# Routed experts' weights held in SBUF and copied by GpSimd, instead of gathered from DRAM for each block

### What does this kernel compute?

```python
sh = _gelu(jnp.einsum('td,sdh->sth', xf, sW1) + sb1[:, None, :])
shared = (jnp.einsum('sth,shd->std', sh, sW2) + sb2[:, None, :]).mean(axis=0)
gates = xf @ rW + rb
topk_vals, topk_idx = jax.lax.top_k(gates, TOP_K)
topk_probs = jax.nn.softmax(topk_vals, axis=-1)
w = ...                                   # 2048 x 8, two entries per row
h = _gelu(jnp.einsum('td,edh->eth', xf, W1) + b1[:, None, :])
y = jnp.einsum('eth,ehd->etd', h, W2) + b2[:, None, :]
moe = jnp.einsum('te,etd->td', w, y)
return shared + moe                       # D 128, hidden 512
```

### What does the change do?

The eight experts' weights are loaded into one SBUF tile `wres`: seven while the first attention runs, the eighth, whose place attention still uses, after it. A block's first weights and its bias are copied by GpSimd from `wres` to a ring of four smaller buffers, at an offset that GpSimd loads into a register from the plan `wix`; TensorE loads the same offset and reads the second weights from `wres` in place. The bounds given to the register load are checked when the program runs. Row groups have five buffers, two of them (`xn`) filled ahead of attention's end. The shared weights no longer fit beside attention: they are loaded after it, and GpSimd scales the second of them after the first collects. The late rows are scattered from block 16 on instead of 20, and the collects are issued one per block instead of two.

```diff
-RW = 5
-HS = 3
+RW = 4
+HS, HX = 5, 2
-LATE_SPREAD = 20
-FIRST_COLLECT = BLOCKS[0][1] + RW + 2
+LATE_SPREAD = 16
+FIRST_COLLECT = BLOCKS[0][1] + RW + 1
...
+            def expert(e):
+
+                row_e = wres[:, WROW * e:WROW * (e + 1)]
+                load(row_e[:, 0:HID0], t["L0_ffn_W1"][e], w_loaded)
+                load(row_e[:, HID0:HID0 + KT0], t["L0_ffn_b1"][e].rearrange("(k p) -> p k", p=P), w_loaded)
+                load(row_e[:, HID0 + KT0:].rearrange("p (k d) -> p k d", k=KT0),
+                     t["L0_ffn_W2"][e].rearrange("(k p) d -> p k d", p=P), w_loaded)
...
+            for q in range(HX):
+                load_rows(q)
             sp.wait_ge(attended, 1)
-            for q in range(HS):
+            for e in range(EARLY, E0):
+                expert(e)
+            for q in range(HX, HS):
                 load_rows(q)
+            for e in range(SH0):
+                load(w10[:, e, :], t["L0_ffn_sW1"][e], shared_loaded)
+                load(w20[:, e, :, :], t["L0_ffn_sW2"][e].rearrange("(k p) d -> p k d", p=P), shared_loaded)
...
             def weights_of(b):
+
                 if b >= RW:
-                    pool.wait_ge(y0_psum, b - RW + 1)
-                g.indirect_dma_start(wring[:, b % RW, :], None, wcat, bass.IndirectOffsetOnAxis(ap=wix[:, b:b + 1], axis=0))\
-                 .then_inc(w_loaded[b % RW], 16)
+                    pool.wait_ge(h_act, KT0 * (b - RW + 1))
+                at = pool.value_load(wix[0:1, b:b + 1], min_val=0, max_val=(E0 - 1) * WROW)
+                g.tensor_copy(wring[:, b % RW, :], wres[:, bass.ds(at, HID0 + KT0)]).then_inc(w_copied, 1)
+
+            def fold_shared():
+
+                pool.wait_ge(shared_loaded, 16 * 2 * SH0)
+                w20v = w20[:].rearrange("p e k d -> p (e k) d")
+                link(g.tensor_tensor(w20v, w20v, rows[:, 0, 1, :].unsqueeze(1).to_broadcast([P, SH0 * KT0, D]), ALU.mult))
+                link(g.tensor_scalar(w20v, w20v, 1.0 / SH0, None, ALU.mult))
+                g.memset(marks[0:1, 3:4], 0.0).then_inc(gb_folded, 1)
...
+            pool.wait_ge(w_loaded, 16 * 3 * E0)
+            pool.wait_ge(attended, 1)
             for b in range(NBLK):
+                if b == BLOCKS[1][0]:
+                    pool.wait_ge(slots_ready, 2)
                 weights_of(b)
...
+                    collect(*first[b - FIRST_COLLECT])
+            for c, i in first[NBLK - FIRST_COLLECT:]:
+                collect(c, i)
+            fold_shared()
...
-                pe.wait_ge(w_loaded[b % RW], 16 * (b // RW + 1))
+                pe.wait_ge(w_copied, b + 1)
...
+                at = pe.value_load(wix[0:1, b:b + 1], min_val=0, max_val=(E0 - 1) * WROW)
                 for k in range(KT0):
                     last = mm(ps[:, 3 + b % 2, 0:P], hb[:, b % HB, P * k:P * (k + 1)],
-                              wring[:, b % RW, HID0 + D * k:HID0 + D * (k + 1)], start=(k == 0), stop=(k == KT0 - 1))
+                              wres[:, bass.ds(at + (HID0 + KT0 + D * k), D)], start=(k == 0), stop=(k == KT0 - 1))
```

More of the change, by code:

```diff
@@ L40 @@
 GROUP_OF = {b: q for q, (lo, hi) in enumerate(GROUPS) for b in range(lo, hi)}
-RW = 5
-HS = 3
+RW = 4
+HS, HX = 5, 2
 NPLAN = 4
-LATE_SPREAD = 20
-FIRST_COLLECT = BLOCKS[0][1] + RW + 2
+LOADS_AT = {}
+for _q in range(HS, len(GROUPS)):
+    _b = GROUPS[_q - HS][1] - 1
+    LOADS_AT.setdefault(_b if GROUPS[_q][0] < BLOCKS[0][1] else max(_b, 20), []).append(_q)
+EARLY = 7
+LATE_SPREAD = 16
+FIRST_COLLECT = BLOCKS[0][1] + RW + 1
 WROW = 2 * HID0 + KT0
-LD_FFN0 = 2 * SH0 + 5
+LD_FFN0 = 5
 SHARED_H = KT0 * NBLK
@@ L339, in adaln_two_layers @@
         with ExitStack() as s0:
-            hsb = sb("hsb", [P, HS, GB, D], scope=s0)
+            hsb = sb("hsb", [P, HS - HX, GB, D], scope=s0)
+            wring = sb("wring", [P, RW, HID0 + KT0], scope=s0)
             hTb = sb("hTb", [P, 2, CW], scope=s0)
@@ L359, in adaln_two_layers @@
         with ExitStack() as a0:
-            w10 = sb("w10", [P, SH0, HID0], scope=a0)
-            w20 = sb("w20", [P, SH0, KT0, D], scope=a0)
             b10 = sb("b10", [P, SH0, KT0], scope=a0)
             xall = sb("xall", [P, NT, D], scope=a0)
-            wring = sb("wring", [P, RW, WROW], scope=a0)
             zrow = sb("zrow", [P, D], scope=a0)
@@ L378, in adaln_two_layers @@
             wixf = sb("wixf", [P, BLOCKS[0][1]], scope=a0)
-            wix = sb("wix", [P, NBLK], U32, scope=a0)
+            wix = sb("wix", [P, NBLK], I32, scope=a0)
             b20 = sb("b20", [E0 + SH0, D], scope=a0)
@@ L392, in adaln_two_layers @@
             with ExitStack() as s0:
+                wearly = sb("wearly", [P, EARLY * WROW], scope=s0)
                 pr0 = sb("pr0", [P, RING, CW], scope=s0)
             with ExitStack() as s0:
-                hbuf0 = sb("hbuf0", [P, HB - 1, KT0, CW], scope=s0)
[L396 to L400, removed]
+                wres = sb("wres", [P, E0 * WROW], scope=s0)
+                hb = sb("hb", [P, HB, CW], scope=s0)
+                ysb = sb("ysb", [P, 4, D], scope=s0)
+                hbuf0c = sb("hbuf0c", [P, KT0, CW], scope=s0)
+                w10 = sb("w10", [P, SH0, HID0], scope=s0)
+                w20 = sb("w20", [P, SH0, KT0, D], scope=s0)
+            with ExitStack() as s0:
+                hbuf0 = sb("hbuf0", [P, HB - 1, KT0, CW], scope=s0)
+                wT0 = sb("wT0", [E0 + SH0, S], scope=s0)
             with ExitStack() as s0:
+                g_wearly = sb("g_wearly", [P, EARLY * WROW], scope=s0)
                 g_s = sb("g_s", [P, S], scope=s0)
@@ L444, in adaln_two_layers @@
         relrows = nc.dram_tensor("relrows", (3, H, TROW), F32, kind="Internal").ap()
-        wcat = nc.dram_tensor("wcat", (E0 * P, WROW), F32, kind="Internal").ap()
         hs = nc.dram_tensor("hs", (NBLK * P, D), F32, kind="Internal").ap()
@@ L515, in adaln_two_layers @@
         attended, late_psum, late_read = sem("attended"), sem("late_psum"), sem("late_read")
-        w_loaded = [sem(f"w_loaded{i}") for i in range(RW)]
+        w_loaded, w_copied, shared_loaded = sem("w_loaded"), sem("w_copied"), sem("shared_loaded")
         rows_loaded = [sem(f"rows_loaded{i}") for i in range(HS)]
@@ L621, in load_shared @@
             def load_shared():
-                for e in range(SH0):
-                    load(w10[:, e, :], t["L0_ffn_sW1"][e], ld_ffn0)
-                    load(w20[:, e, :, :], t["L0_ffn_sW2"][e].rearrange("(k p) d -> p k d", p=P), ld_ffn0)
                 load(b10[:], t["L0_ffn_sb1"].rearrange("e (k p) -> p e k", p=P), ld_ffn0)
@@ L657, in fast0 @@
                         load_layer1()
-                    elif b < 3 + E0:
-                        scratch_rows(b - 3)
-                    elif b == 3 + E0:
+                    elif b == 3:
                         scratch_zeros()
+                    elif b < 4 + EARLY:
+                        expert(b - 4)
             def general0():
@@ L665, in general0 @@
                 load_layer1()
-                for e in range(E0):
-                    scratch_rows(e)
                 scratch_zeros()
+                for e in range(EARLY):
+                    expert(e)
                 sp.wait_ge(tb_loaded, 32)
@@ L687, in load_rows @@
                     sp.wait_ge(turned_psum, q - HS + 1)
-                load(hsb[:, q % HS, 0:hi - lo, :], hs[P * lo:P * hi, :].rearrange("(b p) d -> p b d", p=P),
-                     rows_loaded[q % HS])
+                i = q % HS
+                load((xn[:, i, :, :] if i < HX else hsb[:, i - HX, :, :])[:, 0:hi - lo, :],
+                     hs[P * lo:P * hi, :].rearrange("(b p) d -> p b d", p=P), rows_loaded[i])
+            for q in range(HX):
+                load_rows(q)
             sp.wait_ge(attended, 1)
-            for q in range(HS):
+            for e in range(EARLY, E0):
+                expert(e)
+            for q in range(HX, HS):
                 load_rows(q)
+            for e in range(SH0):
+                load(w10[:, e, :], t["L0_ffn_sW1"][e], shared_loaded)
+                load(w20[:, e, :, :], t["L0_ffn_sW2"][e].rearrange("(k p) d -> p k d", p=P), shared_loaded)
             for b in range(NBLK):
@@ L696, in _ @@
                 sp.dma_start(ys[P * b:P * (b + 1), :], ysb[:, b % 4, :]).then_inc(ys_stored[b % 4], 16)
-                q = GROUP_OF[b]
-                if b + 1 == GROUPS[q][1] and q + HS < len(GROUPS):
-                    load_rows(q + HS)
+                for q in LOADS_AT.get(b, ()):
+                    load_rows(q)
             sp.wait_ge(x_summed, NC)
@@ L741, in weights_turned, with rows_of @@
         def weights_turned(c):
-            return wring[0:E0 + SH0, c // 2, CW * (c % 2):CW * (c % 2 + 1)]
+            return wT0[:, CW * c:CW * (c + 1)]
+        def rows_of(q, k):
+            i = q % HS
+            return xn[:, i, k, :] if i < HX else hsb[:, i - HX, k, :]
         def hidden_units(n):
-            return hbuf0c[:] if n % HB == HB - 1 else hbuf0[:, n % HB, :, :]
```

(22 more changed lines are left out.)

### What does the profiler show before the change?

The page is one execution under the profiler, slowest core; times in us unless marked ns, Lnnn a source line. Parts: engine busy times, 40 slices in busy tenths (PEclk is TensorE's granted clock), DMA queues, the critical chain, the costliest instruction groups (busy, mean ns, idle before and its releaser), DMA issues.

```text
span 1435.6 us, 21211 instructions
## 1 busy us (share of the span) xinstructions
PE 1246.8 (87%) x8430; PEld 463.9 (32%) x8435; DVE 603.3 (42%) x1515; ACT 1088.5 (76%) x1023; POOL 166.1 (12%) x175
## 2 busy tenths in 40 slices
PE   5699999999999996977987588899999999998885
PEld 4322222222222223976654222222222222222432
DVE  6555443345435423521344466624324323321457
ACT  2499998999999994544322177899999999998462
POOL 2232000000000530556220000000000000000120
PEclk9799999999999998999998679999999999999996
DMA  2122312111250231986000100000000000000000
GB/s 66 45 75 76 96 42 76 60 60 60 60 173 22 96 135 50 294 278 196 15 17 1 36 0 1 0 1 2 1 1 1 1 1 1 1 1 1 1 1 29
DMA packets 69360, 74.33 MB, mean 52 GB/s; under 512 B 14973, under 2 KB 60760, under 8 KB 69256
## 3 DMA queue, kind: packets, MB, share of 16 engines
q1 hardware_dynamic: 60584, 44.50, 10.2%
q0 software_dynamic: 8672, 28.41, 6.0%
HBM read 63.62 MB, written 13.48 MB: 54 GB/s over the span
## 4 chain that ended last, share of the span: by engine, by line
PE 57%; ACT 15%; issue 14%; DVE 13%; DMA 1%; SPq 0%; DVEq 0%; POOL 0%; ACTq 0%; POOLq 0%
PE ps L1389 19%; ACT sb_pr L1036 14%; PE ps L1369 12%; PE ps L1528 3%; PE ps L1536 3%; PE ps L1283 2%; PE ps L1560 2%; PE ps L1546 2%; DVE sb_pr L2069 2%; DVE sb_yb L1805 2%; PE ps L1666 1%; DVE sb_hib L1785 1%; DVE ps L2076 1%; PE ps L1291 1%; DVE sb_kst L1782 1%
## 5 line engine op out<-in xcount | busy, mean ns | idle before, releaser
L1036 ACT ACTIVATE sb_pr<-ps 128x1536 f32<-128x1536 f32 (+1 forms) x684 | 934.2, 1503 | 60.1 <-PE ps L1369 51.9
L1389 PE MATMUL ps<-sb_pr,sb_vh 128*9 128x512 f32 x3072 | 408.1, 604 | 1.6 <-DVE sb_pr L2069 1.4
L1369 PE MATMUL ps<-sb_qst,sb_kst 32*128 32x512 f32 (+3 forms) x1664 | 275.3, 480 | 37.3 <-ACT sb_pr L1036 27.5
L1369 PEld LDWEIGHTS ps<-sb_qst,sb_kst 32*128 32x128 f32 x1664 | 109.8, 186 | 389.9 <-ACT sb_pr L1036 346.5
L2069 DVE TENSOR_TENSOR sb_pr<-sb_pr,sb_tb 128x1024 f32<-128x1024 f32 (+7 forms) x108 | 111.1, 1064 | 78.8 <-ACT sb_pr L1036 77.4
L1389 PE MATMUL ps<-sb_pr,sb_vlo 128*9 128x512 f32 x1024 | 135.8, 603 | 2.7 <-DVE sb_pr L2069 2.5
L1369 PE MATMUL ps<-sb_qst,sb_kB 32*128 32x512 f32 (+3 forms) x576 | 103.9, 470 | 22.6 <-ACT sb_pr L1036 22.1
L2076 DVE TENSOR_TENSOR ps<-ps,sb_dtri 128x384 f32<-128x384 f32 (+2 forms) x128 | 52.1, 430 | 114.3 <-PE ps L1369 114.3
L1087 ACT ACTIVATE sb_hb<-ps,sb_wring 128x128 f32<-128x128 f32 x184 | 52.3, 368 | 60.7 <-PE ps L1528 60.7
L1369 PEld LDWEIGHTS ps<-sb_qst,sb_kB 32*128 32x128 f32 x576 | 41.3, 186 | 154.1 <-ACT sb_pr L1036 137.1
L2082 DVE COPY sb_ot<-ps 128x512 f32<-128x512 f32 x32 | 22.1, 691 | 157.5 <-PE ps L1389 157.5
(11 more groups left out here) (306 smaller groups left out, 1079.5 us busy)
## 6 DMA issues: line engine op xcount, KB each, us to landing
sb_tb<-relrows SPq DMA_DIRECT2D x32, 768.0 KB
wcat<-in_L_ffn_W_dram SPq DMA_DIRECT2D x16, 256.0 KB, 7.1
hs<-sb_zrow SPq DMA_DIRECT2D x1, 2944.0 KB, 16.1
ys<-sb_ysb SPq DMA_DIRECT2D x46, 64.0 KB, 4.1
sb_hsb<-hs SPq DMA_DIRECT2D x10, 256.0 KB, 5.6
sb_x<-in_L_attn_x_dram SPq DMA_DIRECT2D x4, 256.0 KB, 4.6
sb_w<-in_L_ffn_sW_dram SPq DMA_DIRECT2D x4, 256.0 KB
out_dram<-sb_x SPq DMA_DIRECT2D x4, 256.0 KB, 2.3
```

Source lines behind the costliest of these rows:

```text
L1036: a_.activation(probs(L, lo, hi), ps[:, b:b + hi - lo, :], ACT.Exp).then_inc(exp_done[L], 1)
L1369: last = mm(ps[:, n % (SL * SLOTS), lo:hi], keys(v, g)[part, P * kb:P * (kb + 1)], qst[part, b % 2, v, lo:hi], start=True, stop=True)
L1389: last = mm(ps[32 * h:32 * h + VM, 6 + b % 2, :], v_[:, kb, GH * g + h, 0:VM], probs(L, GH * t + h, GH * t + h + 1)[:, 0, :], start=(kb == ...
```

### How long did it take before?

| | us |
|---|---|
| median of 3 runs | 1435.12 (1434.29 to 1435.37) |
| the profiled execution's own time | 1437.31 |
| its span | 1435.6 |
| TensorE busy | 1246.8 (87%) |
| ScalarE busy | 1088.5 (76%) |
| VectorE busy | 603.3 (42%) |
| GpSimd busy | 166.1 (12%) |

### What was expected?

It took TensorE, when fed, to bound the routed stage, the rest being waits for weights and 1.8 us for rows. 1435.1 - 12.5 + 1 + 4 + 9 gave about 1436.5 us, range 1423 to 1450; faster 0.39, within 0.2% 0.18, slower 0.43.

### Did it help?

New time over old: 0.995, so faster.

The kernel became faster: 1429.07 us (median of 15 runs, 1422.04 to 1433.70) where the kernel before, timed beside it, took 1436.56 us (1430.00 to 1443.14). The ratio is 0.995, with a 95% interval of 0.9935 to 0.9965, so 5 to 9 us less.

A forecast was written before the change was run, and what follows sets the result against it.

The forecast's parts named there:

- the first term: Stage of the 46 routed blocks: copies replace DMA gathers thought still in flight; with the row wait, about 12.5 us gained.
- the 6 us left for GpSimd's late rows: Routed blocks: of 16.6 us of weight waits, 6 us stay where GpSimd also issues late rows at about 1.2 us each.
- The register loads: TensorE, every routed block: load, check and additions for four addresses leave 0.2 us a block exposed, 9 us in all.
- strongest way to the other side: Routed blocks: register loads hide entirely behind queued products, only gains and 5 us of costs count, 1428 us; no separate chance.
- way up: Routed blocks: register loads exposed at 0.45 us a block give 1447 us; no separate chance given.
- The fold: Shared experts: GpSimd folds their weights after the collects, TensorE waits before its second shared hidden product; about 4 us added.
- The late expert: Behind the first attention: the last expert's weights are loaded only then, adding about 1 us.

### Why was the prediction wrong?

The forecast was 1436.5 us, no change or a little slower, and the kernel takes 1429.07 us where before takes 1436.56 us: a ratio of 0.995 (0.9935 to 0.9965). The main cause: TensorE no longer waits for the routed blocks' weights. The waits ahead of a block's first products fell from 16.6 to 3.0 us and the one for gathered rows from 1.8 us to none. With the second weights read at a fixed place, so without the register loads, the stage of the 46 blocks (from their first product to the first one of the shared experts) took 97.05 us instead of 115.94 us, 18.9 us less. With the register loads it took 108.55 us.

Term by term, the prediction against what the traces showed, up to the second hidden product of the shared experts:

| term | predicted, us | measured, us |
|---|---|---|
| waits for weights and rows removed | -12.5 | -18.9 |
| eighth expert loaded behind attention | +1 | +1.5 |
| GpSimd folds the shared weights late | +4 | +1.25 |
| TensorE's register load in every block | +9 | +9.6 |
| lower clock at the stage's start in the recorded run | none | +1.9 |
| sum | +1.5 | -4.6 |

**The step that failed** is the first term. The prediction saw a late block wait 1.88 us, took GpSimd to be long done and the gather of the weights to be still in flight, and put the gain at 12.5 us, with 6 us of waits left standing. GpSimd was not done. In the late blocks it issued one gather and two collects without a pause, 3.75 us a block, and TensorE's blocks came 3.6 to 3.9 us apart; the gather may have been in flight, but it was issued late. Halving every gather's bytes left 14.5 us of the weight waits and shortened the stage to 110.33 us; issuing one collect per block instead of two, alone, in the kernel before, left 11.5 us, a stage of 110.32 us and a ratio of 0.9949 (0.9929 to 0.9969). Issue and transfer each held part of the stage, and a copy of 0.616 us takes most of both away: with the copies in place, putting the two collects per block back brought only 1.4 us of waits back ahead of the first products. Of the 6 us left for GpSimd's late rows, 3.0 us stayed. Another 3 us of the 18.9 are TensorE's busy time (92.57 us against 95.63 us), which the prediction did not have.

**The register loads** were named as one of the largest terms, 9 us, and measured 9.6 us. The raw difference between the stages with and without them is 11.5 us, but the first 20 us of the recorded run of after had a granted clock of 0.77, the one without them 0.89. From the fifth block on, both at full clock, the difference is 8.8 us, 0.21 us a block where the prediction had 0.2: the load with its check 6.8 us of it, the four additions and register addresses 2.0 us. The prediction's strongest way to the other side, that these loads hide behind queued products and the time is 1428 us, came near the measured time by luck: they don't hide, and the waits were worth more. (Its way up, 0.45 us a block, adds up to 1448 us by its own terms, not 1447.)

**The clock** was no term of the prediction. The +1.9 us is the difference between the first four blocks of after (13.23 us) and of the same code with two collects per block (11.30 us, at a clock of 0.91). No run shows that the change brings it.

**The fold** was mis-sized: 4 us predicted, 1.25 us measured from the first to the second hidden product of the shared experts (7.21 us against 5.96 us), since 6 us already pass there in the kernel before.

**The late expert** was about right against before, 1.5 us. Against a kernel that loads no expert there it holds the first product back by 4.45 us. In that kernel the first products started 2.24 us behind attention's end and waited 0.97 us for GpSimd's first copies, not for rows, which the change fetches ahead of attention's end.

The Trainium skill's page Perfetto Trace Analysis (DMA Instruction — SWDGE (GPSIMD)) says that the record of a DMA issued by GpSimd ends when its descriptors are written, not when the data have moved. The trace agrees: a gather's record is 0.94 us, and it landed 5.3 us (median, 580 to 670 us) behind its issue. The first number, with the 0.30 us between two of them, set the pace of the late blocks; the second is the latency.

What stays open is the size of the gain in the recorded run of after. The timed runs show 5 to 9 us; from attention's end to layer 1's decision flag that run took 262.37 us where before took 264.73 us, 2.4 us less. The granted clock (third figure from the end) is lower in it, 0.88. With two collects per block, otherwise the same kernel, it was 0.90, as in the kernel before, and the stretch took 257.35 us, 7.4 us less than before. Before, after, and after with two collects per block:

```profile
557.96:822.69 264.73, 209.72 (x1282) 159.00 (x1285) 96.09 (x324) 90.71 (x240) 76.93 (x81) 0.90 0.39 120
```

```profile
556.06:818.43 262.37, 215.85 (x1282) 162.83 (x1285) 96.74 (x324) 90.83 (x240) 72.00 (x89) 0.88 0.16 43
```

```profile
556.70:814.05 257.35, 211.26 (x1285) 159.27 (x1285) 96.60 (x323) 90.72 (x240) 71.92 (x89) 0.90 0.16 44
```

Behind the flag, in code that the change leaves alone, the recorded run of after took 605.5 us at a clock of 0.97, that of before 612.9 us at 0.95, and five of the six experiments 612.3 to 612.6 us at 0.95. So the recorded run of after stands apart on both sides of the flag; that its clock is the whole reason isn't shown, as there is one trace of it. Nor does any run undo the five buffers for row groups or the earlier scatter of the late rows alone, so what part of the 18.9 us is theirs isn't shown.

### What carries over to other kernels?

Where a consumer waits for "issue" in a late block, lay the producer's queue beside it in the timeline: three indirect DMAs back to back are a pace, here 3.75 us a block with 4112 and with 2056 bytes a row. Before a transfer is redesigned, move the other work off the issuing queue and time that alone; here moving collects brought 0.9949, as much as the whole redesign with 0.995. And price a register load per block by a kernel with a fixed address, not by the waits, and compare the two where the granted clock is the same: 4.4 us of waits stood for about 9.6 us, and the plain difference of the stages, 11.5 us, held about 1.9 us of clock.

### What did the runs show of the hardware that was not expected?

- A register loaded in TensorE's queue, checked and used for four addresses cost 0.21 us a block (8.8 us over 42 blocks at full clock), although I had read about 0.4 us of slack per block from the timeline. More of it is inside the products' records (4.9 us) than in idle time ahead of them (3.8 us).
- Halving the bytes of the gathers shortened their median landing only from 5.3 to 3.5 us, and that of the 256 KB row loads beside them from 6.5 to 4.6 us (issues from 580 to 670 us).
